# First block's A loads on ScalarE's queue, degree and scale regrouped, 74-row block last but one: a graph layer on one core

## What was changed

Block 0's three A pieces are issued at the head of ScalarE's list instead of SyncE's, on the same semaphores. The first two partial sums are added between pieces 1 and 2. `degree` no longer multiplies by 0.5 (the factor is dropped from degree and g_scale together), and a new value `positive` (row sum above zero, 1.0 or 0.0) is made next to it; for block 0 both come straight from the partial sums. `g_scale` is then one operation, power by positive by power, and `d_scale` of all blocks is one operation behind the tail's g. On block 0, `scales` stands before `rest_row`, and the head copy waits for two pieces of the sum. Stage 3 takes the blocks in the order 0 to 8, 10, 9 (`THIRD`).

```diff
+    THIRD = [*range(NB - 2), NB - 1, NB - 2]
...
-                sp.dma_start(S[:, 0, c0:c1], A[0:P, c0:c1]).then_inc(load_first[j], 16)
...
+            for j, m in enumerate(THIRD):
+                sp.wait_ge(drained, NB + j + 1)
+                for p0, p1 in ((0, P),) if m < FULL else ((0, T64), (T64, TAIL)):
+                    sp.dma_start(out[m * P + p0:m * P + p1, :], y_out[p0:p1, m, :]).then_inc(out_done, 16)
...
-                act.wait_ge(row_summed, k + 3)
+                act.wait_ge(row_summed, k + 3 if k > 0 else 2)
...
+            for j, (c0, c1) in enumerate(FIRST_CUTS):
+                act.dma_start(S[:, 0, c0:c1], A[0:P, c0:c1]).then_inc(load_first[j], 16)
             x_moments(0)
...
+            act.wait_ge(d_ready, 1)
             for i in range(LO):
                 act.wait_ge(bank_done, i + 1)
...
+                    if j == 1:
+                        dve.wait_ge(row_summed, 2)
+                        nc.vector.tensor_tensor(part_sums[:, 3:4], part_sums[:, 0:1], part_sums[:, 1:2],
+                                                ALU.add).then_inc(row_total, 1)
                 dve.wait_ge(row_summed, 3)
-                nc.vector.reduce_sum(row_sum[:, 0:1], part_sums[:, :], mybir.AxisListType.X).then_inc(row_total, 1)
                 dve.wait_ge(row_total, 1)
+                nc.vector.tensor_scalar(base[:, 0, 1:2], part_sums[:, 2:3], part_sums[:, 3:4], TINY,
+                                        ALU.add, ALU.max).then_inc(degree_ready, 1)
+                nc.vector.tensor_scalar(positive[:, 0:1], part_sums[:, 2:3], part_sums[:, 3:4], 0.0,
+                                        ALU.add, ALU.is_gt).then_inc(positive_ready, 1)
...
-                nc.vector.scalar_tensor_tensor(out=d_scale[0:r, b:b + 1], in0=row_sum[0:r, b:b + 1], scalar=0.0,
-                                               in1=power[0:r, b, 1:2], op0=ALU.is_gt, op1=ALU.mult
-                                               ).then_inc(d_ready, 1)
-                dve.wait_ge(d_ready, b + 1)
-                nc.vector.tensor_scalar(g_scale[0:r, b:b + 1], d_scale[0:r, b:b + 1], 0.5, power[0:r, b, 0:1],
-                                        ALU.mult, ALU.mult).then_inc(scale_ready, 1)
+                dve.wait_ge(positive_ready, b + 1)
+                nc.vector.tensor_scalar(g_scale[0:r, b:b + 1], power[0:r, b, 1:2], positive[0:r, b:b + 1],
+                                        power[0:r, b, 0:1], ALU.mult, ALU.mult).then_inc(scale_ready, 1)
...
             add_first_rows()
-            degree(0)
+            scales(0)
             rest_row(0)
-            scales(0)
             rest_g(0)
...
+            nc.vector.tensor_tensor(d_scale[:, :], power[:, 0:NB, 1], positive[:, 0:NB], ALU.mult).then_inc(d_ready, 1)
...
-            for m in range(NB):
-                if m + 4 > LO:
-                    pe.wait_ge(drained, m + 4)
+            for j, m in enumerate(THIRD):
+                if j + 4 > LO:
+                    pe.wait_ge(drained, j + 4)
```

More of the change, by code:

```diff
@@ L89, in graph_layer @@
         squares = sb("squares", [P, NB + 1], f32)
-        part_sums = sb("part_sums", [P, 3], f32)
+        part_sums = sb("part_sums", [P, 4], f32)
+        positive = sb("positive", [P, NB + 1], f32)
         row_sum = sb("row_sum", [P, NB + 1], f32)
@@ L93, in graph_layer @@
         power = sb("power", [P, NB + 1, 2], f32)
-        d_scale = sb("d_scale", [P, NB + 1], f32)
+        d_scale = sb("d_scale", [P, NB], f32)
         g_scale = sb("g_scale", [P, NB + 1], f32)
@@ L119, in graph_layer @@
         power_ready = sem("power_ready")
+        positive_ready = sem("positive_ready")
         d_ready = sem("d_ready")
@@ L149, in column @@
                 return S_hi, (i - LO) * P, cols_of(i)
-            return AT, (c - C_THIRD) * P, cols_of(c - C_THIRD)
+            i = THIRD[c - C_THIRD]
+            return AT, i * P, cols_of(i)
         block = ctx.enter_context(nc.Block())
@@ L369, in degree @@
                 r = rows_of(b)
-                nc.vector.tensor_scalar(base[0:r, b, 1:2], row_sum[0:r, b:b + 1], 0.5, TINY,
-                                        ALU.mult, ALU.max).then_inc(degree_ready, 1)
+                nc.vector.tensor_scalar(base[0:r, b, 1:2], row_sum[0:r, b:b + 1], TINY, None,
+                                        ALU.max).then_inc(degree_ready, 1)
+                nc.vector.tensor_scalar(positive[0:r, b:b + 1], row_sum[0:r, b:b + 1], 0.0, None,
+                                        ALU.is_gt).then_inc(positive_ready, 1)
             def scales(b):
@@ L431, in z_rest, with result @@
                                                op1=ALU.subtract).then_inc(drained, 1)
-            def result(m):
+            def result(j):
+                m = THIRD[j]
                 r = cols_of(m)
-                dve.wait_ge(chunk_used, C_THIRD + m)
-                nc.vector.tensor_tensor(y_out[0:r, m, :], bank[(3 + m) % 8][0:r, :], x_res[0:r, m, :],
+                dve.wait_ge(chunk_used, C_THIRD + j)
+                nc.vector.tensor_tensor(y_out[0:r, m, :], bank[(3 + j) % 8][0:r, :], x_res[0:r, m, :],
                                         ALU.add).then_inc(drained, 1)
             add_first_rows()
-            degree(0)
+            scales(0)
             rest_row(0)
-            scales(0)
             rest_g(0)
@@ L463, in _ @@
             rest_column(C_SECOND + 1)
+            dve.wait_ge(d_ready, 1)
             for i in range(LO):
@@ L472, in _ @@
             dve.wait_ge(res_done, 32)
-            for m in range(NB):
-                result(m)
-                if m + len(SECOND) < NB:
-                    rest_column(C_THIRD + m + len(SECOND))
+            for j in range(NB):
+                result(j)
+                if j + len(SECOND) < NB:
+                    rest_column(C_THIRD + j + len(SECOND))
         @block.tensor
@@ L525, in _ @@
             pe.wait_ge(drained, LO)
-            for m in range(NB):
-                if m + 4 > LO:
-                    pe.wait_ge(drained, m + 4)
-                order = [*range(FULL - 1), FULL, FULL - 1] if m == 0 else range(NB)
-                output(C_THIRD + m, bank[(3 + m) % 8][0:cols_of(m), :], cols_of(m), z, order)
+            for j, m in enumerate(THIRD):
+                if j + 4 > LO:
+                    pe.wait_ge(drained, j + 4)
+                order = [*range(FULL - 1), FULL, FULL - 1] if j == 0 else range(NB)
+                output(C_THIRD + j, bank[(3 + j) % 8][0:cols_of(m), :], cols_of(m), z, order)
 def kernel(x, adj):
```

## What the kernel has to compute

```python
def adjacent_mat(adj):
    adj = adj + eye(N)
    deg = sum(adj, axis=1)
    dinv = where(deg > 0, deg ** (-0.5), 0.0)
    return dinv[:, None] * adj * dinv[None, :]

h = maximum(layernorm(x), 0.0)                # per row, eps 1e-5
out = x + (A @ adjacent_mat((A + A.T) * 0.5)) @ h
```

## Baseline

| | us |
|---|---|
| median of 3 runs | 181.61 (181.34 to 183.07) |
| the profiled execution | 181.94 |
| its span, first to last instruction | 180.2 |
| PE busy | 164.4 (91%) |
| DVE busy | 85.4 (47%) |
| ACT busy | 77.1 (43%) |
| POOL busy | 29.1 (16%) |

### Its profile

How to read it: one execution, slowest core, us unless ns; L and a number is a source line. 1 busy time by engine, 2 the same in 40 slices (tenths; PEclk the granted TensorE clock), 3 DMA queues, 4 the chain that set the end, 5 groups by cost and what they waited for, 6 DMA issues and landing times.

```text
span 180.2 us, 1916 instructions
## 1 busy us (share of the span) xinstructions
PE 164.4 (91%) x704; PEld 131.0 (73%) x704; DVE 85.4 (47%) x140; ACT 77.1 (43%) x134; POOL 29.1 (16%) x55
## 2 busy tenths in 40 slices
PE   0029999999999999999999999999999999999992
PEld 0027888888888888886788888888888888888760
DVE  0457767888885974965054134251331513401101
ACT  4468879898995983914324023031130320100000
POOL 1125955345324610000000000000000000000000
PEclk9999999999999999999999999999999999999999
DMA  6999999988996000000013942010110101101001
GB/s 180 352 407 412 408 412 384 337 325 322 310 302 159 4 0 0 0 0 0 4 34 85 395 161 88 28 62 0 58 58 0 58 4 58 58 0 58 22 36 34
DMA packets 8745, 25.29 MB, mean 140 GB/s; under 512 B 877, under 2 KB 1133, under 8 KB 8737
## 3 DMA queue, kind: packets, MB, share of 16 engines
q1 hardware_dynamic: 8737, 25.18, 38.9%
HBM read 22.26 MB, written 2.77 MB: 139 GB/s over the span
## 4 chain that ended last, share of the span: by engine, by line
PE 91%; DMA 3%; DVE 2%; SPq 1%; ACT 1%; issue 0%
PE bank L482 91%; DMA S<-in_adj_dram 3%; SPq L164 1%; DVE ring L385 1%; ACT ring L283 1%; SPq L165 0%; ACT g L294 0%; DVE y_out L436 0%; DVE S L352 0%; SPq L160 0%; DVE g_scale L380 0%; DVE d_scale L376 0%
## 5 line engine op out<-in xcount | busy, mean ns | idle before, releaser
L482 PE MATMUL bank<-g,ring 128*128 128x512 f32 (+1 forms) x352 | 83.8, 402 | 12.2 <-ACT g L294 12.2
L482 PEld LDWEIGHTS bank<-g,ring 128*128 128x128 f32 (+1 forms) x352 | 66.3, 189 | 29.3 <-issue 12.2
L482 PE MATMUL bank<-z,ring 128*128 128x512 f32 (+1 forms) x352 | 80.8, 391 | 0.0
L482 PEld LDWEIGHTS bank<-z,ring 128*128 128x128 f32 (+1 forms) x352 | 64.7, 184 | 15.9
L301 ACT CAST ring<-AT 128x1408 fp32r<-128x1408 f32 (+1 forms) x11 | 14.6, 1324 | 47.1 <-PE bank L482 47.1
L436 DVE TENSOR_TENSOR y_out<-bank,x_res 128x512 f32<-128x512 f32 (+1 forms) x11 | 7.6, 692 | 52.1 <-PE bank L482 45.2
L420 DVE TENSOR_TENSOR ring<-AT,ring 128x1280 fp32r<-128x1280 f32 (+1 forms) x11 | 15.8, 1440 | 6.0 <-ACT ring L301 6.0
L363 DVE SCALAR_TENSOR_TENSOR S<-S,AT 128x1354 f32<-128x1354 f32 (+1 forms) x11 | 17.4, 1581 | 0.6 <-POOL S L211 0.4
L385 DVE TENSOR_TENSOR ring<-S,ring 128x1024 fp32r<-128x1024 f32 x10 | 12.3, 1233 | 7.9 <-ACT ring L283 7.9
L306 ACT ACTIVATE z<-bank,d_scale 128x512 fp32r<-128x512 f32 (+1 forms) x12 | 7.4, 693 | 14.5 <-PE bank L482 14.5
L283 ACT CAST ring<-S 128x1024 fp32r<-128x1024 f32 x11 | 11.4, 1035 | 2.5 <-DVE S L352 2.5
(11 more groups left out here) (39 smaller groups left out, 37.5 us busy)
## 6 DMA issues: line engine op xcount, KB each, us to landing
AT<-in_adj_t_dram SPq DMA_DIRECT2D x10, 677.0 KB, 6.2
S<-in_adj_dram SPq DMA_DIRECT2D x10, 677.0 KB, 7.9
x_in<-in_x_dram SPq DMA_DIRECT2D x11, 256.0 KB, 5.1
x_res<-in_x_dram SPq DMA_DIRECT2D x1, 2560.0 KB, 9.7
out_dram<-y_out SPq DMA_DIRECT2D x10, 256.0 KB
AT<-in_adj_t_dram SPq DMA_DIRECT2D x2, 256.0 KB, 3.4
S<-in_adj_dram SPq DMA_DIRECT2D x2, 256.0 KB, 4.4
AT<-in_adj_t_dram SPq DMA_DIRECT2D x1, 507.8 KB, 7.2
```

The lines of the kernel that those rows point to most:

```text
L482: return nc.tensor.matmul(dst, stationary, rhs[0:r, parts[1], :], start=first, stop=final)
```

## Timing with the edit

The kernel now needs 1.2% less time.

The changed kernel takes **178.95 us** (median of 4 runs, 178.74 to 179.48) against 181.48 for the kernel before beside it (4 runs, 180.88 to 183.07): a ratio of 0.9878, with a 95% interval from 0.984 to 0.9917, or 2.2 us (1.5 to 2.9). Measured again with the experiments it was 0.9871 (0.9821 to 0.9922).

A forecast was written before the change was run, and what follows sets the result against it. PE, fed without a break after its first wait, bounds the kernel, so only an earlier start or shorter end helps: 1.23 + 0.2 + 0.35 = 1.78 us off the profiled 181.94, less 0.33 for the median, gives 179.8 us (178.8 to 181.2).

The forecast's parts named there:

- The chain from piece 2 to PE: Block 0's start: piece 2 starts at 8.16 us, g_scale 1.23 us earlier than before, PE at 10.96.
- The loads at the start: Block 0's A loads on ScalarE's queue as well as SyncE's: data come earlier, worth +0.2 us.
- Both bounds: Block 0's loads: -0.65 us if the queues share evenly, +0.7 if two queues fill the early transfer and the dip goes.
- The end: After PE's last matmul: last block of 128 rows with one output issue, last landing 0.35 us earlier.
- The feed: PE at steps 1 and 2: blocks 1 and 2 have g ready in time, a pause of 0.1 us at most, taken as none.
- I let this move with the start: PE's first 24 matmuls, 7.5 us with part at the slower pace, were taken to shift with PE's earlier start.
- the pause: Rival at PE's step 2: later blocks' loads gain nothing, the start counts for 1.13 us, 180.1 us; chance 0.14.
- The sum: Whole kernel: 1.23 for g_scale, 0.2 for loads and 0.35 for the end make 1.78 us gained.
- the slower one: Rival at block 0's loads: two queues hinder each other at 201 GB/s, PE starts 2.3 us later, 183.5 us; chance 0.07.
- sharing at its full price: Rival at block 0's loads: A's later pieces crowd the first, costing 0.65 us, 180.7 us; chance 0.23.
- the full gain of the loads: Rival at block 0's loads: they gain their full 0.7 us, step 2 permitting, 179.4 us; chance 0.18.
- the range: Whole kernel's time: 178.8 to 181.2 us, held for 8 in 10.

The follow-up runs named there:

- useless matmuls: Changed kernel with GpSimd's tail masks late, plus 28 matmuls without use ahead of PE's first step: 178.69 us, ratio 0.9855.

## Afterwards

### Why the prediction was right

- **The chain from piece 2 to PE**: forecast 10.96 - 8.16 = 2.80 us, measured 2.81 to 2.83 in all seven executions that have the new order and parts and no useless matmuls. Against 4.07 that is 1.25 us. Of the inner rows, the addition cost 0.16 but let piece 2 start 0.08 after it; the degree starts at 8.40, 0.54 after piece 2, as forecast (0.55). Power follows 0.37 later (0.30 forecast), g_scale 0.03 after power's end (I had allowed 0.12), and it takes 0.28 instead of 0.21. These errors cancel, so the hit to 0.02 is in part luck.
- **The loads at the start**: forecast +0.2. The diagonal started 0.22 earlier in the profiled execution, but that does not hold on average: it starts at 5.75 over the six executions with the old loads and at 5.81 over the seven with A on ScalarE's queue and x first. Piece 2 starts at 8.06 and 7.87 on average, 0.2 earlier as forecast, with a spread of 0.9 and 0.7 within the two groups, so the size is uncertain. Both bounds were at work: x arrived 0.8 us later, and from 4.5 to 5.0 us the DMA engines moved 377 to 406 GB/s in all eight executions with two queues, against 201 to 348 in the six with one. The Trainium skill's rule on going round between queues ("DMA: Bandwidth & Descriptors", Queues, rings and completion order) agrees with the later x, but did not decide the time.
- **The end**: forecast 0.35, measured 0.40 to 0.42 in every pair of profiles.
- **The feed**: the changed kernel waited at neither step 1 nor step 2 in its two profiles, as forecast. But the reasoning of this step failed: "I let this move with the start" took step 0 to be a constant 7.5 us. It lasts 6.9 to 8.2, so the spare time at step 2 shifts by more than the 0.93 us on which I rested. That the pause stayed away was in part the luck of those executions: the first had 0.22 us to spare. Where step 0 is short and the loads are on one queue, the pause is 0.60 at step 2 and 0.27 at step 1, not 0.1.
- **The sum**: 1.78 forecast, 2.2 measured (1.5 to 2.9), so the forecast lies inside the interval. The repeats of both kernels differ by 1.97 at PE's start, 0.03 in step 0, 0.41 after PE and nothing between, 2.40 in the span. What they have above the sum lies at PE's start, where the loads gave 0.72 beside the chain's 1.25; in the first pair of profiles they gave 0.26. Neither kernel paused, so the pause that the queue edit can avert is no part of this difference; it shows only when that edit is undone. The excess of the first pair of profiles, 0.99, was the slow pace of a single execution and no part of the change.

The rivals: the slower one did not happen, and sharing at its full price (180.7) did not either. The pause did not come in the changed kernel, but it does when the queue edit is undone. The result is nearer to the full gain of the loads (179.4) than to the forecast, and only 0.15 us inside the lower edge of the range. Since the loads differ by up to 0.9 us between executions with the same order of loads, these runs do not tell whether that term was too small or the executions were lucky.

### What to carry to other kernels

When an engine that is never idle is made to start earlier, list the spare time of its next inputs too: an edit that is worth nothing alone can be what keeps them ahead. On an engine with a strict list look for a short step that stands behind a wait for a later block's load, as the power did here behind the next diagonal. And compare profiles stretch by stretch with a repeat of each kernel before a difference is put down to an edit.

### What the runs showed that was not expected

The first matmuls follow 0.427 us apart, the pace of 512 columns at 1.2 GHz, and then 0.229, near that of 2.4 GHz. The granted clock of 1.00 in the windows of step 0 does not contradict this: the trace's first record of the full clock begins at 16.28 us in the kernel before and at 14.32 in the changed one, 0.1 us after the slow pace ends, and within 0.2 of that in all thirteen traces that have such a record. The stretch ahead of the first record is counted as 1.00 without one. So at the start of a trace the distance of the matmuls tells the clock, and the granted clock of a window does not.

How many matmuls are slow differs from execution to execution of the same kernel (8 and 10 in the two of the changed kernel, 9 and 10 in those of before, 6 to 13 over all that have no useless matmuls). That is up to 1.4 us in one execution, more than half the effect measured here. The Trainium skill ("TensorE: Matmul & The Clock Gate", Part 1) calls the count run-variable, with 6, 11 and 14 for one kernel, which agrees.

One execution of before ran the whole of stage 1 at 0.2333 us per matmul instead of 0.229, about 1 us, and none of the thirteen later profiles did; its cause stays open.
